# Finer lane changes, inverse roots begun on GpSimd, and a newly derived order in a two-lane transformer kernel

**Profile.** One profiled execution on the slowest core, in us unless ns is written; L12 is line 12 of the kernel. 1 busy time (PEld: TensorE's weight loads), 2 busy tenths in 40 slices (PEclk: granted clock), 3 DMA queues, 4 the chain that ended last, 5 costly groups with the idle time before them and its releaser, 6 DMA issues.

```text
span 2629.3 us, 37218 instructions
## 1 busy us (share of the span) xinstructions
PE 2351.1 (89%) x13127; PEld 1217.6 (46%) x13127; DVE 1735.2 (66%) x5398; ACT 1274.3 (48%) x2434; POOL 342.0 (13%) x350
## 2 busy tenths in 40 slices
PE   6787788988997979999979999988989989999987
PEld 2565345555554545454434445542334332333554
DVE  6667976775324765578677675758786678874563
ACT  2334444542232224555536565545656636676553
POOL 3102442342200200000100000010001010001011
PEclk9899898999997979999989999998999989999998
DMA  5666430000001230002331100043130032110120
GB/s 188 165 180 192 127 99 15 21 21 5 13 1 32 93 46 13 25 13 61 117 92 42 44 13 13 13 136 91 42 68 17 25 114 73 50 44 7 49 69 16
DMA packets 150926, 160.65 MB, mean 61 GB/s; under 512 B 33391, under 2 KB 120258, under 8 KB 150476
## 3 DMA queue, kind: packets, MB, share of 16 engines
q1 hardware_dynamic: 150740, 158.28, 21.1%
HBM read 97.39 MB, written 60.19 MB: 60 GB/s over the span
## 4 chain that ended last, share of the span: by engine, by line
PE 68%; DVE 18%; ACT 5%; DMA 3%; issue 3%; POOL 1%; SPq 1%; ACTq 0%; DVEq 0%; POOLq 0%
PE bank L1285 10%; PE bank L1257 8%; PE bank L1232 8%; PE bank L1798 7%; PE bank L1819 5%; PE bank L1261 4%; PE bank L2273 4%; DVE max L1358 3%; PE bank L894 3%; PE bank L2450 3%; PE bank L1720 3%; PE bank L2275 2%; PE bank L1102 2%; DVE stats L779 1%; ACT work L1299 1%
## 5 line engine op out<-in xcount | busy, mean ns | idle before, releaser
L1299 ACT ACTIVATE work<-bank 128x512 f32<-128x512 f32 (+1 forms) x1216 | 691.0, 596 | 439.9 <-PE bank L1261 203.5
L1355 DVE CUSTOM_DVE_ANT_0 bank<-bank,weights 128x512 f32<-128x512 f32 x512 | 347.1, 702 | 115.8 <-PE bank L1232 114.3
L1232 PE MATMUL bank<-k_stack,q_stack 97*128 97x512 bf16 x896 | 354.6, 401 | 60.5 <-DVE max L1358 27.0
L1358 DVE TENSOR_REDUCE max<-bank 128x1 f32<-128x512 f32 x512 | 330.6, 683 | 74.0 <-PE bank L1232 71.7
L1257 PE MATMUL bank<-q_stack,k_stack 99*128 99x512 bf16 x896 | 342.2, 386 | 11.8 <-ACT work L1299 8.1
L1798 PE MATMUL bank<-hT,weights 128*128 128x512 f32 x512 | 252.8, 608 | 8.5 <-ACT work L1844 4.0
L1232 PEld LDWEIGHTS bank<-k_stack,q_stack 97*128 97x128 bf16 x896 | 88.5, 99 | 285.7 <-DVE max L1358 125.9
L1261 PEld LDWEIGHTS bank<-ident_b,weights 128*128 128x128 bf16 x2048 | 158.5, 97 | 100.2 <-issue 5.2
L1819 PE MATMUL bank<-weights,work 128*128 128x256 f32 x768 | 195.3, 385 | 4.5 <-DVE work L1879 3.9
L1261 PE MATMUL bank<-ident_b,weights 128*128 128x128 bf16 x2048 | 198.8, 219 | 0.0
L1819 PEld LDWEIGHTS bank<-weights,work 128*128 128x128 f32 x768 | 140.3, 190 | 75.7 <-issue 32.9
(11 more groups left out here) (242 smaller groups left out, 3602.4 us busy)
## 6 DMA issues: line engine op xcount, KB each, us to landing
q_stack<-parts_q SPq DMA_DIRECT2D x60, 384.0 KB, 4.0
parts_q<-parts SPq DMA_DIRECT2D x46, 384.0 KB, 2.6
k_stack<-parts_k SPq DMA_DIRECT2D x40, 384.0 KB, 5.0
weights<-parts_q SPq DMA_DIRECT2D x36, 384.0 KB, 3.7
parts_q<-parts SPq DMA_DIRECT2D x46, 256.0 KB, 2.9
parts_k<-parts SPq DMA_DIRECT2D x24, 384.0 KB, 2.6
parts_k<-parts SPq DMA_DIRECT2D x24, 256.0 KB, 2.9
weights<-in_L_e_w SPq DMA_DIRECT2D x12, 512.0 KB, 5.8
```

The costliest lines, as they stand in the source:

```text
L1232: m = pe.e.matmul(bank.ap[:, :], self.q(g)[0:MAX_ROW, h, qt * P:(qt + 1) * P], k_stacks[self.key, g].ap[0:MAX_ROW, h, half * BLK:(half + 1 ...
L1299: ac.e.activation(p.ap[0:self.nk, :], banks[self.key, "exp", g, i].ap[0:self.nk, :], ACT.Exp).then_inc(*probs.tick((self.key, g, i)))
L1355: ve.e.tensor_tensor_reduce(bank[:, :], bank[:, :], mask_bias[:, qt, half * BLK:(half + 1) * BLK], 1.0, -3.4e38, ALU.add, ALU.max, to).the ...
L1358: ve.e.tensor_reduce(to, bank[:, :], AX_X, ALU.max).then_inc(*maxima.tick((self.key, g, i)))
```

**Old kernel.**

| | before |
|---|---|
| time, median of three | 2639.07 us |
| profiled execution, its own time | 2630.6 us |
| its span | 2629.3 us |
| granted TensorE clock, mean | 0.951 |
| TensorE (PE) busy | 2351.1 us, 89% |
| VectorE (DVE) busy | 1735.2 us, 66% |
| ScalarE (ACT) busy | 1274.3 us, 48% |
| GpSimd (POOL) busy | 342.0 us, 13% |
| chain that ended last | PE 68%, DVE 18%, ACT 5%, DMA 3%, issue 3% |

**Reference program.**

```
L0: h = ln(x)*(1+scale)+shift; x += gate * window_attention(h)      # 16 heads of 16, windows of 128, shifted by 64
    h = ln(x)...;             x += gate * topk_cross_attention(h)   # 77 context rows, the 16 best kept
    h = ln(x)...;             x += gate * swiglu(h)                 # hidden 1024
L1: layer norm, attention to prototypes, 3 routed experts (hidden 512), a gate
L2: full attention (1024 x 1024, rope, mask), cross attention (77), gelu MLP
L3: full attention (1024 x 1024), cross attention (77), gelu MLP
ln(x) = (x - mean) / sqrt(var + eps)
```

**Modification.** The generators now yield after nearly every operation, so that a lane change is possible there; stages have no counted beats in the merge any more. ORDER holds run lengths, taken from the lanes in turn, in five new texts. The inverse root takes variance plus eps and the power -0.5 on GpSimd, and one Newton step on VectorE instead of three. The memsets of the stacked rows move from the start stage to a stage of their own behind the first norm. The texts are cut here, as are the many added yields.

```diff
-def counts(text):
-    n = 0
+def runs(text, lanes):
+    lane = n = 0
     for c in text:
         n += DIGITS.index(c)
         if c != "Z":
-            yield n
-            n = 0
-
-
-def weave(order, first, second):
-
-    steps, one, two = counts(order), beats_of(first), beats_of(second)
-    for n in steps:
+            yield lane, n
+            lane, n = (lane + 1) % lanes, 0
+
+
+def merge(order, *programs):
+    for lane, n in runs(order, len(programs)):
         for _ in range(n):
-            next(two)
-        next(one, None)
-    assert all(next(p, "end") == "end" for p in (one, two))
...
 ORDER = {
     "tensor": (
-        "0c58o0000000000000000e02110000420400060000000060001000b2202000200020200000902000000010008000000020200000610000000000"
...
+        "3b6g112d11fc722121454682j26211h1v1431242849272a2ckb442912241t9n1f24341d166g246e451325b945evc246161412123614366216251"
...
-        def inverse_root(ve, key, y, room, var, eps):
+        def inverse_root(ve, key, y, v, w):
+
+            ve.wait_ge(*pool_done[key, "root"])
+            yield from newton_step(ve, key, y, v, w, 0)
+            vec.also((key, "root"), (key, "root", 2))
+
+        def root_guess(po, key, y, v, var, eps):
 
             n, p = y.shape[1], y.shape[0]
-            v, w = room[0:p, 0, 0:n], room[0:p, 1, 0:n]
-            ve.e.tensor_scalar(v, var, eps, None, ALU.add).then_inc(*vec.tick((key, "root", 0)))
-            ve.wait_ge(*vec[key, "root", 0])
-            ve.e.tensor_scalar(w.bitcast(I32), v.bitcast(I32), 1, None, ALU.logical_shift_right).then_inc(*vec.tick((key, "root", 1)))
-            ve.wait_ge(*vec[key, "root", 1])
-            ve.e.tensor_scalar(y.bitcast(I32), w.bitcast(I32), -1, ROOT_GUESS, ALU.mult, ALU.add).then_inc(
-                *vec.tick((key, "root", 2)))
-            for i in range(3):
-                ve.wait_ge(*vec[key, "root", 3 * i + 2])
-                newton_step(ve, key, y, v, w, 3 * i + 3)
-                if i == 0:
-                    yield
-            vec.also((key, "root"), (key, "root", 11))
+            po.wait_ge(*vec[key, "means"])
+            po.wait_ge(*pool_done.latest)
+            po.e.tensor_scalar(v, var, eps, None, ALU.add).then_inc(*pool_done.tick((key, "variance")))
+            po.wait_ge(*pool_done[key, "variance"])
+            po.e.tensor_tensor(y, v, minus_half[0:p, 0:n], ALU.pow).then_inc(*pool_done.tick((key, "root")))
...
+            def pool(self, po):
+                b, lo, hi = self.b, self.tiles[0], self.tiles[-1] + 1
+                yield from rest(len(self.tiles) // 2)
+                root_guess(po, self.key, rstd[b][:, lo:hi], newton[b][:, 0, lo:hi], mv[b][:, lo:hi, 1], self.eps)
+                yield
...
-            ([mods["L0"]], [early(0, "v")] + of(0, "n1", "k", "q") + [begin_win] + of(0, "v"), [Rest(3), LoadTokens(1), Rest(1)]),
+            ([mods["L0"]], [early(0, "v")] + of(0, "n1") + [StackRows()] + of(0, "k", "q") + [begin_win] + of(0, "v"), [Rest(3), LoadTokens(1), Rest(1)]),
...
-            weave(ORDER["tensor"], *[[(s.tensor(pe), s.beats) for s in lane] for lane in lanes[0:2]])
+            merge(ORDER["tensor"], *[itertools.chain.from_iterable(s.tensor(pe) for s in lane) for lane in lanes[0:2]])
```

More of the change, by code:

```diff
@@ L2 @@
+import itertools
 from contextlib import ExitStack
@@ L188, in rest @@
         yield
[L191 to L194, removed]
-            yield
-        assert next(program, "end") == "end"
 DIGITS = "0123456789abcdefghijklmnopqrstuvwxyzABCDEFGHIJKLMNOPQRSTUVWXYZ"
@@ L206 @@
[L206 to L209, removed]
@@ new lines @@
+        "314121236111e1Zpb54x1822212D2q2542292a252O232u254c14291i291p241d442214522424341ea4241212261423481Z763212626314f11954"
+        "83334333533311c382631331633413c31221334234119376562473f3g3634334733333122133145322d25242433356287236Z7a6292911111315"
+        "5266162g27241944221463721123273d772d4552762119232251441t4f2q1b752821452Zac115111413152424221814141712191514122512292"
+        "91724321b443422144222123aa2121414122614141222221u642123223d411233211135463236333621154c37353436324535353321132145143"
@@ new lines @@
+        "433353321114637385214354637372311213312351656262424363c43272333114b323h4512241a2Z18623182924111a532621322152412c533b"
+        "2d23253221261a2723241a2323342645182c2439214231532426273658242a452Xd21213122213223319254439191217291734223b2c24142412"
+        "442412241t941212161m1d2d2c1618141a161O6d292e2e3c4b343d39144d3a23163133354c37363a33211d4d3c211d36263415361d3722123f34"
+        "3331163736362739461c3d2912221d211d36371d3c25272822363a442d39241d2d2c2a192j1r92151219121927346c82234l6222232232453211"
@@ new lines @@
+        "3232423332333224411435221233323342322422473234cda1e824437816242326162423352644112724432Zr4"),
+    "vector": (
+        "0g1t21112k3a191m182a129a425131bdd23241924211h35262111174vdj21vm3ad8526226891o24122s5135242414e71c219j1b973c312218191"
+        "12m1811362518221225c5171P362311223e225a213o3139331d1r151y362h15251f241545551351111g424d14414o81494c4549474p474o434A4"
+        "24g8F6f1713355c1231211l323A623w826a6gc535111n5k6k6A6922127a6p6D733i8i553511415E71316411ar7h4a454842464v8i474i8m48cac"
+        "916375513123j14bMe8c76132111257ce68242418546cfce73157e282286t623b8164676382111162chm86376161e15d4d6142254144246121e2"
+        "4123a9N8w676d6k625k5c6468ba5y6q6M721a2i8b97484a1812185612645a423245112u6g142216121a2424252d5g141418121276182a636121m"
+        "Z27a5434k4422vb18h4638221g72442258322222641545222422685414362224545432246216421212249e32221c249864649g18b49a58343212"
+        "5a6224122652322822121864343q32326632983234343e84643638326836343w34346e486432361256663442121214242cb471CH4k7al2746we2"
+        "5b426g7222222256324424525212222629543222122642421542222248a41222445652142621225654122423245c3624a21c6934527412544952"
+        "24642856124222322b31213212221a2b3236f6386a3b34343a373686363c3236313431693466353a426424345412145416Gbf2dz4u443c567642"
+        "624212143211141Sd4152634223a471k74282e27421832272a22421c543422295652182229244418541822292c54541b22222242143222142428"
+        "2942164218172828245p5e92121z663a5bb1k16He3338326635c7323435335239656635956467635bl6832kbcb32353539353b343537647a1Zp4"),
@@ new lines @@
+    "scalar": (
+        "0Zbi52c61d6d6d2716551h6958iZal964596465641hbZ8k312511k4748355Zl5Aj588ga8i898o8hg62315231fc7bc6e14242722j6787e6419661"
+        "a7e776117737pc742241e324c4dfa4a88858a8d8d838Boz78471o11cf72GH7g7878Mp21451b75s5edl565d9GX1M72648d7y621a76747b7c7I7tb"
+        "61c321q383b4Wd46r545Gar8w5n5m5GSO385Qg26447322422264e52226c5222244832248n5622244652424c3222222446fVg6621444a7381c644"
+        "444a2341234443c4234e736127238463w36843Xj474324417341434144a14324216321oYZbg222222246322422244c3226216832242222463222"
+        "246a3242244c334622445622244c78622g85324Mca13643212323212727236321234321c78324b3632127a7g324272621a621262173Qk4624344"
+        "364214844c144qyY384822144c4848341Zbg22824244g3222464a342726244i3a22242a493624222448362624284h3628282a4a322622244d542"
+        "s8Zgg41aaof78wg364473344264833242324439bbjf4sm443944334234443ZC8"),
@@ L328, in counts @@
+    "pool": (
+        "0ZDr5Qb8381ARc6ZfZz8341wRc6ZWZBJZZZZZZZZf54Za73DN3"),
+    "sync": (
+        "0212h0520c110908418408408308208010508810e0r02801g02g018c0881020g1aj01g70g41070g60g0b014M10w01w20Zk10b10Zu10ZZZVk0E01"
+        "0710410a2Zmk0C602210o0E020A0Zj10ZX710c0I60Dt0wa10806010e0qm0w40670w01w20q01w510f0Zm60C40qb06g0w80qg0680wk0WH0Ic0E10c"),
+}
+def runs(text, lanes):
+    lane = n = 0
     for c in text:
@@ L330, in counts @@
         if c != "Z":
-            yield n
-            n = 0
-def weave(order, first, second):
-    steps, one, two = counts(order), beats_of(first), beats_of(second)
-    for n in steps:
-        for _ in range(n):
-            next(two)
-        next(one, None)
-    assert all(next(p, "end") == "end" for p in (one, two))
-def merge(order, *lanes):
-    programs = [beats_of(parts) for parts in lanes]
-    for lane in order:
-        next(programs[int(lane)])
+            yield lane, n
+            lane, n = (lane + 1) % lanes, 0
+def merge(order, *programs):
+    for lane, n in runs(order, len(programs)):
+        for _ in range(n):
+            next(programs[lane])
     assert all(next(p, "end") == "end" for p in programs)
@@ L436, in build_program @@
         cst = [sb(f"ctx_stats{b}", [LC, 10]) for b in range(B)]
-        newton_ctx = sb("newton_ctx", [P, 2, 1])
+        newton_ctx = sb("newton_ctx", [P, 2, B])
+        minus_half = sb("minus_half", [P, NT])
         cosT, sinT = wC[:, 4096:4608], wC[:, 4608:5120]
@@ L564, in pool @@
             def pool(self, po):
-                for i, (q, k) in enumerate(((q_buf[0], k_buf[0]), (q_buf[1], k_buf[1]), (window_q, window_k))):
-                    if i:
-                        po.wait_ge(*pool_done.latest)
+                po.e.memset(minus_half[:, :], -0.5).then_inc(*pool_done.tick("minus_half"))
+                yield
+        class StackRows(Stage):
+            def pool(self, po):
```

(48 more changed lines are left out.)

164 lines of the change are left out of this document (50 added, 114 removed).

**Estimate beforehand.** The prediction took TensorE to bound the kernel, busy 2351.1 of 2629.3 us. From 2639 it took 33 us of waits and 10 us of clock, added 5 us of new waits, and got 2601 us, range 2560 to 2642.

**After the run.** New time over old: 0.963, so faster.

The changed kernel takes 2538.28 us (median of four runs, 2534.25 to 2540.68) against 2636.38 before: a ratio of 0.963, interval 0.9605 to 0.9655, so 98 us less. (The kernel before has one run more here than in its table above, which moves its median from 2639.07.) The two profiled executions took 2630.6 and 2540.7 us, which is 90 us apart, so what is read from the traces adds up to 90 and not to 98.

A forecast was written before the change was run, and what follows sets the result against it.

The forecast's parts named there:

- TensorE sets the time, and only its idle time and its clock can be won: TensorE busy 2351.1 of 2629.3 us; only 278 us idle and what a granted clock below full speed adds can be won.
- I put 10 us there and gave them to the clock: TensorE's clock was to give back 10 us, as stretches from 2234 and 920 us stand at 1.00 and 0.86.
- A quarter of about 130 us of waits, 33 us: Of 96.5 us of TensorE waits in the cited rows and some 30 us in smaller ones, a quarter, 33 us, goes.
- the three longest named ones: TensorE's waits on VectorE: norms' transposes 44.0 us for z tiles, score matmuls 27.3 and 25.2 us for maxima; 96.5 us.
- The waits of the norms' transposes would shrink with the rest: Transposes wait 44.0 us on VectorE's z tiles, read mostly as VectorE serving the other lane first, which reordering can change.
- The waits for maxima: Score matmuls wait 27.3 and 25.2 us for VectorE's maxima, read mostly as VectorE serving the other lane first.
- The root's latency unchanged, only relief for VectorE: Nine of twelve VectorE operations go, at most 1.9 us a root or 50 us over 26; a root's latency stays unchanged.
- 5 us of new waits for transfers and GpSimd: New waits for transfers and GpSimd, counted as 5 us against the gains.
- The feared waits in GpSimd's queue: Roots held in GpSimd's in-order queue: 2 us on each of 26, half on path, about 2665 us; slower chance 0.15.
- The range: The whole kernel's time was predicted as 2601 us, in a range of 2560 to 2642.

**Why the prediction missed, though the direction was right.**

**The cause.** The new order of the work, on the engines and in the DMA queue together, makes the gain: TensorE stops less often (284 idle stretches over 60 ns instead of 381), idles 70.5 us less and is busy 19.4 us less. With the order of the kernel before put back and the new roots kept, the kernel takes 2624.5 us against 2538.3: 86 of the 98 us. With the old order only up to 1040 us and the new one behind it, it takes 2557.9: 67 us come from the second part, where one batch's full attention shares the engines with the other's MLP. The larger share of the 86 us are lane changes inside beats, the short groups of operations that the kernel before never split: with the 580 split beats made whole the kernel takes 2593.1 us, and with the order of whole beats searched again 2587.7, so 49 to 55 us hang on them, as far as one search can tell.

**TensorE sets the time, and only its idle time and its clock can be won.** Half right. It is the bottleneck, and idle time fell by 70.5 us, from 278.2 to 207.7. But busy time fell as well, by 19.4 us, with not one matmul fewer. I put 10 us there and gave them to the clock; the mean clock is 0.951 in both, and TensorE's busy time at the lower level went from 193.1 to 189.4 us, which is worth 2 us. In the last two stretches with equal counts of matmuls (4519) and clocks of 0.96 to 0.97, busy time went from 863.6 to 849.1 us. Each stop of TensorE costs the gap and the overlap with the matmul before it: a score matmul at the full clock adds 390 ns of busy time behind a stop and 218 behind another matmul.

**A quarter of about 130 us of waits, 33 us.** This is the step that failed and that broke the range: the waits that a new order can reach were put at the three longest named ones, 96.5 us, and some 30 us of smaller ones. (A quarter of these 126.5 us is 32 and not 33.) The quarter was about right, the base was not. The three named waits lost 20.3 us, 21%, from 96.5 to 76.2. All the rest of TensorE's idle time, 181.7 us of which I had counted 30, went to 131.5, so 50 us were won where I had put at most 8. They lie in stops of nearly every length: of the whole idle time, stops of up to 1 us lost 27.5 us, those of 1 to 2 us 20.3, and those over 5 us 23.8, as seven became three; only those of 2 to 5 us lost nothing. Of the idle time lost, 22 us lie in the first 1040 us and 48 behind.

**The waits of the norms' transposes would shrink with the rest.** Wrong here: 44.0 us before, 44.1 after. They wait for a chain (statistics, means, root, first normalized tile). It isn't out of reach of the order, though: with whole beats searched again they waited 35.6 us, and with the roots back on VectorE 56.2. Why the new order left them at 44 stays open. The waits for maxima did what was forecast and more, 52.5 to 32.1 us, 39% less. That VectorE had been inside the other lane's beat there is likely, as with the beats made whole they are 41.3 us.

**The root's latency unchanged, only relief for VectorE.** The latency was wrong, and the roots' worth was put at nothing. The root's own operations take as long as before: about 2.2 us with the sum and the power on GpSimd and three operations on VectorE behind them, and 2.3 us for the chain of twelve. But from the last statistics to the finished root the 26 roots took 103 us together before, 75 after, and 99 with the new order and the roots on VectorE, as VectorE does other work while GpSimd computes. The relief by the roots was 35 us (1700.0 us busy in the old order against 1735.2), of at most 50 forecast; the other 13 of the 48.5 us go with the order. I gave the roots nothing in the sum, and they are worth 11 us in the old order (2624.5 against 2635.4) and 21 in the new one (2559.4 with the roots back on VectorE), which was made with them in it. Of these 21, the norms' transposes show 12 us of longer waits, which points to the shorter way to the root more than to the relief; the two were not put back one by one.

**5 us of new waits for transfers and GpSimd.** About right in size, by other waits than named. The changed kernel is 7.7 us behind at 269 us. TensorE waits 9.2 us for the modulation weights; the longest part of it, 6.5 us, is the wait ahead of the first matmul, which was 6.7 us before and for VectorE, so most of that is not new. The feared waits in GpSimd's queue hardly came: 22 of the 26 sums began 0.09 us after the last statistics, the other four 0.4 to 1.0 us after them. What I left out is the move of the memsets: beside them seven normalizations on VectorE took 1.4 to 2.0 us each instead of 0.41. It was not tested by itself; in the kernel with the roots back on VectorE the memsets ran early again, and it was 2 us ahead at the first exponentials. The queue is sensitive all the same: with its old order under the new compute order the kernel takes 2576.7 us, 38 more, and of the 42.5 us between the profiled executions 31.5 are lost in the window attentions in the first 300 us.

**The range.** 2560 to 2642 left no room for an order that wins everywhere by little. The time of the likeliest case should have counted all of TensorE's idle time and what stops add to its busy time: a quarter of 278 us and 19 for the overlap is 89 us, which is the difference of the two profiled executions (90); the medians are 98 apart. The roots' share lies inside these and is not added. That sum is made after the fact.

**What to carry to other kernels.**

Where two streams of work share in-order engines, price a finer or better interleaving against all idle time of the bottleneck engine, not against its longest named waits, and don't count on dependency chains such as a norm's, whose waits stayed at 44 us here. Let the order change streams inside a multi-operation step: here that was worth about half of the gain, as far as one search can tell. Derive the engines' orders and the DMA queue's together, since the old order put back on the queue alone gave back 38 us. Price a short chain that moves to another engine by the time from its input to its result, other work between included, and not by its own operations alone.

**What the runs showed that I had not expected.**

- TensorE's busy time grows with the number of its stops, for the same matmuls: 2331.7 us with 284 idle stretches over 60 ns, 2348.7 with 351 (the beats made whole), 2351.1 with 381 (before). It doesn't follow the count alone: the old order with the new roots has 373 and 2358.0 us, at a mean clock of 0.946. With the old order of the DMA queue there were 285 stretches and 2342.0 us of busy time, at a mean clock of 0.944 against 0.951.
- GpSimd's power of -0.5 takes 1667 ns on 128x8 and 1112 on 128x4, and an add of one constant to the same tiles 240 and 260 ns: a few elements a partition, at 4 to 7 times the price, and still in time.
- The roots on GpSimd relieve VectorE by 35 us of busy time in the old order and 34 in the new one, and are worth 11 us and 21. The new order was made with them in it, so this doesn't show that relief is worth more with fewer stops.
- On VectorE, a normalization of 128x256 took 1.4 to 2.0 us beside GpSimd's memsets of a few rows; the median over all 136 was 0.41 us.
